# A patch embedding fed by pixels that are laid out feature by feature, without transposes on the chip

### What does this kernel compute?

```python
# X: (128, 3, 224, 224), W: (128, 2352)
patches = X.reshape(B, C, N_PATCHES, PATCH, N_PATCHES, PATCH)
patches = patches.transpose(0, 2, 4, 1, 3, 5).reshape(B, N_PATCHES * N_PATCHES, IN_D)
tokens = jnp.einsum('bpi,hi->bph', patches, W) + b
cls = jnp.broadcast_to(class_token[None, :, :], (B, 1, HID))
tokens = jnp.concatenate([cls, tokens], axis=1)
h = tokens * pos_embed[None, :, :]
h = jnp.concatenate([h, txt], axis=1)     # txt: (128, 77, 128)
...
h = h + attention(layernorm(h))
h = h + experts(layernorm(h))
```

### What was edited?

The host hands over the pixels in another order: for each row of patches, features x patches x images, so that a load brings 128 features on the partitions, and for each the 8 patches of 128 images. 2352 features are 18 chunks of 128 and a rest of 48. The rest of the even patches lies on partitions 0 to 63 and that of the odd ones on 64 to 127, both filled up with zeros. Sorting, transposes and copies are gone; six loads of 512 KB may be on their way instead of three of 448 KB; the sums of a row lie in one of two pairs of banks, which the rows use in turn; even patches go to the first bank of a pair, odd ones to the second. The diff without the buffers and the layout by the host:

```diff
-ROWS = 4
-KC = ROWS * PATCH
-STRIPS = PATCH // ROWS
-CHUNKS = CH * STRIPS
-X_RING = 3
-T_RING = 3
+FEATURES = CH * PATCH * PATCH
+CHUNKS = FEATURES // 128
+REST = FEATURES - CHUNKS * 128
+X_RING = 6
+ACC_SETS = 2
...
             with sp.Fori(0, GRID) as gy:
                 for k in range(CHUNKS):
 
-                    sp.wait_ge(sorted_, gy * CHUNKS + (k + 1))
-                    sp.dma_start(xbuf[:, k % X_RING].rearrange("p r w -> p (r w)"),
-                                 x_v[:, k // STRIPS, gy, k % STRIPS, :]).then_inc(x_in[k % X_RING], 16)
+                    sp.wait_ge(x_used, gy * CHUNKS + (k + 1))
+                    sp.dma_start(xbuf[:, k % X_RING].rearrange("p g b -> p (g b)"),
+                                 x_main[gy, k]).then_inc(x_in[k % X_RING], 16)
+                    if k == 0:
+                        sp.wait_ge(acc_done, gy + 1)
+                        sp.dma_start(rest.rearrange("p g b -> p (g b)"), x_rest[gy]).then_inc(rest_in, 16)
...
-            act.sem_inc(act_copied, T_RING)
             with act.Fori(0, GRID) as gy:
 
+                act.wait_ge(acc_read, gy + ACC_SETS)
                 act.dma_start(posb[:, bass.ds(gy * GRID + 1, GRID), :],
                               pos_v[:, bass.ds(gy * GRID + 1, GRID), :]).then_inc(row_in, 16)
                 act.dma_start(m.h[:, bass.ds(gy * TXT_ROW + N_IMG_TOK, TXT_ROW), :],
                               txt[:, bass.ds(gy * TXT_ROW, TXT_ROW), :]).then_inc(row_in, 16)
-                for k in range(CHUNKS):
-                    n = gy * CHUNKS + k
-
-                    act.wait_ge(transposed, n * 2 + (X_CREDIT + 2))
-
-                    act.wait_ge(chunk_done, n + 1)
-                    nc.scalar.activation(xT[0:KC, k % T_RING, HALF:GRID, :],
-                                         blocks_of(tp[:, 2 * (k % T_RING) + 1, :], HALF), ACT.Copy).then_inc(act_copied, 1)
...
-            pe.sem_inc(transposed, X_CREDIT)
-            pe.sem_inc(chunk_done, T_RING)
-            pe.wait_ge(ident_made, 2)
-            pe.wait_ge(const_in, N_CONST)
-
-            def transposes(gy, k, half):
-                n = gy * CHUNKS + k
-
-                pe.wait_ge([dve_copied, act_copied][half], n + 1)
-                for g in range(HALF):
-                    gx = HALF * half + g
-                    last = pe.transpose(tp[:, 2 * (k % T_RING) + half, g * P:(g + 1) * P],
-                                        xsort[:, k % X_RING, gx, :], m.ident[:, :])
-                last.then_inc(transposed, 1)
-
-            def products(gy, k):
-                n = gy * CHUNKS + k
-
-                pe.wait_ge(dve_copied, n + 1 + T_RING)
-                pe.wait_ge(act_copied, n + 1 + T_RING)
-                for g in range(GRID):
-                    last = pe.matmul(acc[:, g // HALF, (g % HALF) * D:(g % HALF + 1) * D],
-                                     xT[0:KC, k % T_RING, g, :], wT[:, k, :], start=False,
-                                     stop=(k == CHUNKS - 1 and g % HALF == HALF - 1), skip_group_check=True)
-                last.then_inc(chunk_done, 1)
-
-            with pe.Fori(0, GRID) as gy:
+            pe.sem_inc(x_used, X_RING)
+            pe.sem_inc(acc_done, 1)
+            pe.wait_ge(ident_made, 1)
+            pe.wait_ge(bias_in, N_CONST)
+            pe.wait_ge(const_in, 16 * W_PIECES)
+
+            def row(gy, u):
 
                 pe.wait_ge(acc_read, gy + 1)
                 for b in range(2):
-                    pe.matmul(acc[:, b, :], ones, bias4, start=True, stop=False, skip_group_check=True)
+                    pe.matmul(acc[:, u, b, :], ones, bias4, start=True, stop=False, skip_group_check=True)
                 for k in range(CHUNKS):
-
-                    pe.wait_ge(sorted_, gy * CHUNKS + (k + 1 + X_RING))
-                    transposes(gy, k, 0)
-                    transposes(gy, k, 1)
-                    if k >= PRODUCT_LAG:
-                        products(gy, k - PRODUCT_LAG)
-                for k in range(CHUNKS - PRODUCT_LAG, CHUNKS):
-                    products(gy, k)
+                    pe.wait_ge(x_in[k % X_RING], (gy * (CHUNKS // X_RING) + (k // X_RING + 1)) * 16)
+                    for g in range(GRID):
+                        last = pe.matmul(acc[:, u, g % 2, g // 2 * D:(g // 2 + 1) * D], xbuf[:, k % X_RING, g, :],
+                                         wT[:, k, :], start=False, stop=False, skip_group_check=True)
+                    last.then_inc(x_used, 1)
+                pe.wait_ge(rest_in, gy * 16 + 16)
+                for g in range(GRID):
+                    part = slice(P // 2 * (g % 2), P // 2 * (g % 2 + 1))
+                    last = pe.matmul(acc[:, u, g % 2, g // 2 * D:(g // 2 + 1) * D], rest[part, g // 2, :],
+                                     wT[part, CHUNKS, :], start=False, stop=(g // 2 == HALF - 1), skip_group_check=True)
+                last.then_inc(acc_done, 1)
+
+            with pe.Fori(0, GRID // ACC_SETS) as pair:
+                for u in range(ACC_SETS):
+                    row(pair * ACC_SETS + u, u)
 
         @block.vector
         def _(dve):
-            dve.sem_inc(sorted_, X_RING)
-            dve.sem_inc(dve_copied, T_RING)
-            dve.sem_inc(acc_read, 1)
-
-            def sort(gy, k):
-                n = gy * CHUNKS + k
-                dve.wait_ge(x_in[k % X_RING], (gy * (CHUNKS // X_RING) + (k // X_RING + 1)) * 16)
-
-                dve.wait_ge(transposed, n * 2 + 2)
-                dve.tensor_copy(xsort[:, k % X_RING].rearrange("p g (r w) -> p g r w", w=PATCH),
-                                xbuf[:, k % X_RING].rearrange("p r (g w) -> p g r w", w=PATCH)).then_inc(sorted_, 1)
+            dve.sem_inc(acc_read, ACC_SETS)
 
             def text_statistics(gy, i):
 
                 at = gy * TXT_ROW + (N_IMG_TOK + i * TXT_PIECE)
                 group_statistics(dve, m, [(at, TXT_PIECE)], stat_step, (gy * (TXT_PIECES + 1) + i) * 3, gate)
 
-            with dve.Fori(0, GRID) as gy:
-                for k in range(SORT_AHEAD):
-                    sort(gy, k)
-                for k in range(CHUNKS):
-                    n = gy * CHUNKS + k
-                    if k + SORT_AHEAD < CHUNKS:
-                        sort(gy, k + SORT_AHEAD)
-
-                    dve.wait_ge(transposed, n * 2 + (X_CREDIT + 1))
-                    dve.wait_ge(chunk_done, n + 1)
-                    dve.tensor_copy(xT[0:KC, k % T_RING, 0:HALF, :],
-                                    blocks_of(tp[:, 2 * (k % T_RING), :], HALF)).then_inc(dve_copied, 1)
-                    if k in TXT_AT:
-                        if k == TXT_AT[0]:
-                            dve.wait_ge(row_in, gy * 32 + 32)
-                        text_statistics(gy, TXT_AT.index(k))
-
-                dve.wait_ge(chunk_done, gy * CHUNKS + CHUNKS + T_RING)
+            def row(gy, u):
+                dve.wait_ge(row_in, gy * 32 + 32)
+                for i in range(TXT_PIECES):
+                    text_statistics(gy, i)
+
+                dve.wait_ge(acc_done, gy + 2)
+                at = gy * GRID + 1
+                pairs = [ap[:, bass.ds(at, GRID), :].rearrange("p (g b) d -> p b g d", b=2) for ap in (m.h, posb)]
                 for b in range(2):
-                    at = gy * GRID + (1 + HALF * b)
-                    last = dve.tensor_tensor(m.h[:, bass.ds(at, HALF), :], blocks_of(acc[:, b, :], HALF),
-                                             posb[:, bass.ds(at, HALF), :], ALU.mult)
+                    last = dve.tensor_tensor(pairs[0][:, b], blocks_of(acc[:, u, b, :], HALF), pairs[1][:, b], ALU.mult)
                 last.then_inc(acc_read, 1)
...
+            with dve.Fori(0, GRID // ACC_SETS) as pair:
+                for u in range(ACC_SETS):
+                    row(pair * ACC_SETS + u, u)
```

More of the change, by code:

```diff
@@ L39 @@
 SCALE = float(D) ** -0.5
-ROWS = 4
-KC = ROWS * PATCH
-STRIPS = PATCH // ROWS
-CHUNKS = CH * STRIPS
-X_RING = 3
-T_RING = 3
+FEATURES = CH * PATCH * PATCH
[3 more added lines that the diff above has]
+ACC_SETS = 2
 HALF = GRID // 2
-PRODUCT_LAG = 2
-SORT_AHEAD = 2
 TXT_AT = (4, 9, 14)
@@ L130, in bcast_last, with build_embed @@
     return ap.unsqueeze(2).to_broadcast([ap.shape[0], ap.shape[1], n])
-def build_embed(nc, m, x, txt, tok_wT, tok_b, cls, pos, attn_w, alpha, beta, wqT, bq, keysT):
+def build_embed(nc, m, x_main, x_rest, txt, tok_wT, tok_b, cls, pos, attn_w, alpha, beta, wqT, bq, keysT):
     with ExitStack() as ctx:
[L138 to L143, removed]
+        (bias_in, const_in, pos_in, row_in, weights_in, zeroed, ident_made, rest_in, x_used,
+         acc_done, acc_read, cls_made, stat_step, gate) = new_semaphores(
+            nc, ctx, "e", "bias_in const_in pos_in row_in weights_in zeroed ident_made rest_in x_used "
+            "acc_done acc_read cls_made stat_step gate")
         x_in = [ctx.enter_context(nc.semaphore(f"e_x_in{i}")) for i in range(X_RING)]
         o = 0
[L147 to L153, removed]
```

(76 more changed lines are left out.)

### What did one profiled run look like?

One profiled execution on the slowest core, in us unless ns is written; L12 is line 12 of the kernel. 1 busy time (PEld: TensorE's weight loads), 2 busy tenths in 40 slices (PEclk: granted clock), 3 DMA queues, 4 the chain that ended last, 5 costly groups with the idle time before them and its releaser, 6 DMA issues.

```text
span 8831.4 us, 200729 instructions
## 1 busy us (share of the span) xinstructions
PE 7217.1 (82%) x60401; PEld 6762.2 (77%) x60401; DVE 6529.7 (74%) x33049; ACT 4551.6 (52%) x13754; POOL 6042.7 (68%) x6332
## 2 busy tenths in 40 slices
PE   8976688888888888888888888888888888888864
PEld 8964687887877877877877877877877877877863
DVE  4568777777777777777778777778778778777863
ACT  2243465565565565565565555555555555555542
POOL 0043677777777777777777777777777777777777
PEclk9999787887887887887887887888888888888875
DMA  5522576676676676675676676666666666666753
GB/s 184 168 98 81 167 227 189 216 224 186 214 223 187 212 223 187 215 222 186 215 223 187 215 220 187 219 218 190 219 215 192 215 215 193 215 215 190 223 162 100
DMA packets 599462, 1729.82 MB, mean 196 GB/s; under 512 B 132148, under 2 KB 175800, under 8 KB 598200
## 3 DMA queue, kind: packets, MB, share of 16 engines
q1 hardware_dynamic: 251712, 876.85, 30.8%
q0 software_dynamic: 294912, 805.70, 30.2%
q10 hardware_dynamic: 51688, 33.67, 1.3%
HBM read 1678.47 MB, written 18.61 MB: 192 GB/s over the span
## 4 chain that ended last, share of the span: by engine, by line
PE 57%; DVE 15%; ACT 8%; issue 7%; POOL 3%; ACTq 0%; DVEq 0%; DMA 0%; POOLq 0%
PE ps L1189 16%; PE ps L1174 12%; PE ps L1213 12%; PE ps L1203 10%; DVE big L1379 5%; PE ps L1155 3%; POOL big L990 3%; PE ps L1145 3%; ACT scratch L1080 2%; DVE scratch L1284 2%; ACT big L1055 2%; DVE big L1400 2%; ACT scratch L1007 2%; ACT scratch L1063 2%; DVE scratch L1279 1%
## 5 line engine op out<-in xcount | busy, mean ns | idle before, releaser
L990 POOL DMA_INDIRECT big<-in_table,scratch x6144 | 5851.4, 952 | 2099.7 <-issue 1921.8
L1189 PE MATMUL ps<-scratch 64*128 64x128 f32 x11776 | 1467.5, 422 | 667.6 <-DVE big L1379 555.5
L1189 PEld LDWEIGHTS ps<-scratch 64*128 64x128 f32 x11776 | 1277.4, 312 | 853.0 <-issue 757.2
L1400 DVE CUSTOM_DVE_ANT_0 big<-big,scratch 128x128 f32<-128x128 f32 x6144 | 1370.9, 287 | 706.7 <-DMA big<-in_table,scratch 706.7
L1080 ACT ACTIVATE scratch<-ident,scratch 128x128 f32<-128x128 f32 x6144 | 1874.3, 392 | 22.7 <-PE ps L1213 11.7
L1213 PE MATMUL ps<-big,scratch 128*128 128x128 f32 x12288 | 1641.1, 291 | 145.3 <-ACT scratch L1080 124.7
L1174 PE MATMUL ps<-scratch,big 128*128 128x128 f32 x11776 | 1504.4, 282 | 248.3 <-ACT big L1055 160.8
L1213 PEld LDWEIGHTS ps<-big,scratch 128*128 128x128 f32 x12288 | 1563.0, 206 | 165.9 <-ACT scratch L1080 124.3
L1174 PEld LDWEIGHTS ps<-scratch,big 128*128 128x128 f32 x11776 | 1401.1, 195 | 320.1 <-ACT big L1055 205.5
L1063 ACT ACTIVATE scratch<-scratch 128x128 f32<-128x128 f32 x2944 | 930.0, 390 | 1063.2 <-DVE scratch L1366 1063.2
L1379 DVE TENSOR_TENSOR big<-big,ps 128x512 f32<-128x512 f32 x1472 | 946.1, 684 | 657.1 <-PE ps L1189 656.9
(11 more groups left out here) (108 smaller groups left out, 5826.7 us busy)
## 6 DMA issues: line engine op xcount, KB each, us to landing
big<-in_down_t SPq DMA_DIRECT2D x736, 512.0 KB
big<-in_up_t SPq DMA_DIRECT2D x736, 512.0 KB
big<-in_table,scratch POOLq DMA_INDIRECT x6144
big<-in_x SPq DMA_DIRECT2D x168, 448.0 KB, 3.9
scratch<-hmid ACTq DMA_DIRECT2D x188, 64.0 KB
out_h<-scratch ACTq DMA_DIRECT2D x142, 64.0 KB
big<-scratch SPq DMA_DIRECT2D x35, 256.0 KB, 2.3
scratch<-big SPq DMA_DIRECT2D x35, 256.0 KB, 2.3
```

Of the source, the lines that this page charges most:

```text
L990: pool.indirect_dma_start(out=rows[:, k, :], out_offset=None, in_=table, in_offset=bass.IndirectOffsetOnAxis(ap=experts[w.buf][:, k:k + 1] ...
L1189: last = pe.matmul(work_ps[(2 * c + side) % G_BANKS][:, i, :], hot1[c % HOT_BUFS][part, i * EXP:(i + 1) * EXP], hot2[c % HOT_BUFS][part, i ...
L1400: last = dve.tensor_tensor_reduce(row, row, xn[w.buf], 1.0, 0.0, ALU.mult, ALU.add, x[:, k:k + 1])
```

### How long did it take before?

| what | before |
|---|---|
| median of 3 runs | 8834.55 us (8831.14 to 8836.3) |
| the profiled execution | 8833.32 us, span 8831.4 us |
| granted TensorE clock, mean | 0.844 |
| TensorE busy, 0 to 538 us | 489.37 us, clock 0.95 |
| VectorE busy, 0 to 538 us | 269.60 us |
| ScalarE busy, 0 to 538 us | 111.23 us |
| DMA engines, 0 to 538 us | 0.54 busy, 166 GB/s |

### What happened to the run time?

The edit saved 2.2% of the run time.

| what | before | after |
|---|---|---|
| median | 8835.42 us (8831.14 to 8843.15, 4 runs) | 8644.98 us (8640.31 to 8649.67, 4 runs) |
| ratio, 95% interval | 1 | 0.9781 (0.9769 to 0.9793) |
| the profiled execution, its span | 8833.32 us, 8831.4 us | 8649.67 us, 8647.9 us |
| TensorE's last record of the embedding ends | 527.5 us | 334.9 us |
| TensorE busy up to there | 489.37 us | 298.56 us |

The account below looks back on a forecast made before the run. TensorE was taken to bound the embedding: 16 us start + 314 us products and bias + 20 us waits + 11 us last statistics = 361 us against about 540 us, a gain of 179 us: 8655 us, between 8625 and 8705.

Parts of the forecast that it names:

- Sorting and copies are off the path: Embedding: VectorE's sorting and both engines' copies leave with the transposes, but are not on the path TensorE bounds; no gain counted.
- The products and the bias, 314 us forecast: Embedding on TensorE: 1216 products at 0.243 us, half-row ones included, 296 us, plus 32 bias records, 18 us; 39 us a row.
- The transfers at 307 GB/s, 35 us a row, close behind TensorE: Embedding loads: about 10.8 MB a row at 307 GB/s of busy time, 35 us against TensorE's 39 us a row.
- The start: Start of the embedding: waits for 1.2 MB of weights behind 3 MB of chunks, 16 us by the same rate.
- 2.5 us of waiting at each row's start, 20 us in all: Row starts: only the first chunk lies ready; five chunks, positions and text come together, adding 2.5 us a row, 20 us.
- Transfers that set the pace, about 8730 us: Embedding alternative: transfers at 217 GB/s set the pace, 50 us a row, kernel about 8730 us; no separate chance given.
- A starved TensorE that loses its clock throughout, about 8970 us: Embedding: TensorE starved at row starts, products twice as long throughout, 8970 us; called very unlikely, slower overall given 0.02.

### Why was the prediction right, and which of its terms were not?

The forecast was 8655 us, within 8625 to 8705; 8645 us were measured, a gain of 190.4 us where 179 were forecast. The main cause is that TensorE, which set the pace of the embedding before and after, is busy 190.8 us less: 489.37 us before, 298.56 us after, because 1344 transposes and some of the products are gone. Its idle time is almost the same (38.1 and 36.3 us), but only by chance: 24.6 us of waits for VectorE, 13.2 for the sorting and 11.4 for the reading of the sums, gave way to 23.9 us of waits for pixels. Two changes undone one at a time show the parts. With 1344 unread transposes put back, and no sorting and no copies, TensorE was busy 144.3 us longer and 131.6 us of the gain were gone. With chunks of 112 features instead of 128, without transposes, it was busy 43.9 us longer and 41 us of the gain were gone. Together that is 188.2 of the 190.8 us. These busy times take in the clock: at its lower level (0.50, which is 1.2 GHz) TensorE was busy for 40.1 us before, in seven stretches behind the starts of seven rows of patches, and for 12.8 us after, in three. Half of such a time is lost, so some 14 of the 190.8 us are clock rather than work, an estimate from these two figures.

Step by step:

- **Sorting and copies are off the path.** Right for the copies, and not wholly for the sorting: TensorE waited 13.2 us for it before, which the profile of the kernel before shows, and 11.4 us for the reading of the sums. With transposes alone put back, without sorting and with two sets of sums, the first wait was gone and the second 5.1 us. That kernel comes within 59 us of the kernel before, and the fewer products account for 41 us of these. The other 18 us fit TensorE's idle time, 38.1 us before and 21.4 us there.
- **The products and the bias, 314 us forecast.** Mis-sized: the whole products, those of the rest and the bias took 273.2 + 9.3 + 17.6 = 300.1 us. The forecast priced a whole product at 0.243 us, from the profile of the kernel before, where the granted clock was 0.95 and products alternate with transposes; after, at 0.98, it is 0.237 us, which makes 7 us of the 14. The forecast read 289 us of products and 169 us of transposes as if each ran in turn, but with the 15.8 us of bias they sum up to 473.8 us, while TensorE was busy for 430.4 us: the busy times of groups that alternate overlap. Another 6 us are the rest, the 48 features of a patch that fill no chunk of 128: the forecast gave its 64 products the full price, 15.6 us, but they took 9.3 us. Eight of them end within 1.16 us, eight whole ones within 2.05 us: products on the two halves of the rows of TensorE's array run side by side. The Trainium skill, "TensorE: Matmul & The Clock Gate", section "Part 3: Packing small matmuls — row/col tiling", says that matmuls on distinct groups of rows run concurrently; by that rule the pairs should take about half, and the trace agrees (1.16 against 2.05 us, or 0.89 against 1.78 us without the 0.27 us of the last record).
- **The transfers at 307 GB/s, 35 us a row, close behind TensorE.** Wrong: the rate was worked out as moved bytes by busy share, 166 / 0.54, and this is no ceiling. With many loads on their way the transfers of the changed kernel moved 414 GB/s (10 to 14 us) and 409 GB/s (64 to 68 us), which makes 26 us of a row's 10.8 MB. A busy engine is not one that moves all it can. The start was put at 16 us by the same rate, which for 4.4 MB gives 14 us; the first matmul began at 12.5 us. The Trainium skill, "DMA: Bandwidth & Descriptors", section "Where 436 GB/s comes from", puts the sixteen ports into SBUF at 435 GB/s; by that ceiling a row would take about 25 us (an estimate from the page's figure), and the measured 414 GB/s stay just under it. By the same section a core's share of the memory's rate, about 358 GB/s, binds for such loads; the measured 414 GB/s lie above it, and here the measurement decides.
- **2.5 us of waiting at each row's start, 20 us in all.** Right in size, in part by luck: 23.9 us were measured, but the 2.5 us were not worked out from the landing times of 4 to 5 us that they were put down to. The mechanism was named as two things together, the queue's stop and the positions and text that come at the same moment, and the runs show that it takes both: with two buffers for the load of the rest, so that the queue does not stop, the waits were 2.2 us; with the positions and text seven chunks later and the stop as it is, 5.5 us. In both, TensorE ended the embedding over 23 us earlier than in the changed kernel, at 309.1 and 311.5 us instead of 334.9 us.
- **Transfers that set the pace, about 8730 us.** Did not come about: from the second row of patches on, the fourth chunk of a row was the last that came late. (With 50 us a row in place of the matmuls and waits, the forecast's own terms add up to about 8720 us.)
- **A starved TensorE that loses its clock throughout, about 8970 us.** The clock fell only for moments: in the second row of patches, behind the longest waits, between 58 and 68 us, the granted clock was 0.85 and 0.73 in two stretches of 4 us (2.4 GHz for one part of them and the lower level, 1.2 GHz, for the other) and 1.00 again behind them. By (1 - 0.85) x 4 + (1 - 0.73) x 4 that cost 1.7 us of full speed. Over the embedding the mean was 0.98, against 0.95 before. It was 0.98 too in the two kernels in which the waits for pixels fell to 2.2 and 5.5 us, so the mean shows no clock lost by these waits.

The errors had different signs: 14 us too much for the matmuls, 3.5 us too much for the start, 4 us too little for the waits. Together that is 13.5 us too much, near the 10 us by which the forecast lies above the measured time; that it lies so close is in part this cancelling.

### What carries over to other kernels?

When the engine that sets the pace also rearranges data, look for a layout from the host in which the rearranging is not needed, and count the gain as that engine's time; work on other engines counts only as far as that engine waits for it (here 13.2 us for the sorting and nothing for the copies). Fill the contraction: a product over 112 rows cost TensorE as much as one over 128. And a single buffer for a small remainder can stop the queue that feeds everything else: give the remainder two buffers, or keep other loads out of the moment at which the ring refills; here either gave about 25 us more.

### What did the runs show of the hardware that was not expected?

The clock also falls where TensorE does not pause. The first rows are from the changed kernel with a second buffer for the load of the rest, by stretches of 4 us: the length, the busy time of TensorE, of its weight loads, of VectorE, ScalarE and GpSimd, then the granted clock, the DMA share and GB/s. A row of patches ends near 90 us with the products on half the rows of the array, and the next begins with the bias matmuls, which read one partition:

```profile
86.00:90.00 4.00, 4.00 (x43) 3.88 (x43) 0.00 (x0) 0.00 (x0) 0.00 (x0) 1.00 0.97 351
90.00:94.00 4.00, 4.00 (x24) 2.63 (x21) 2.94 (x11) 0.00 (x0) 0.00 (x0) 0.86 0.73 282
94.00:98.00 4.00, 4.00 (x28) 4.00 (x28) 0.82 (x9) 0.00 (x0) 0.00 (x0) 0.71 0.77 248
98.00:102.00 4.00, 4.00 (x38) 4.00 (x38) 1.72 (x10) 0.00 (x0) 0.00 (x0) 1.00 0.87 293
```

TensorE is busy for all 4.00 us of each, and yet the granted clock falls to 0.71 behind the boundary between the rows of patches. With 21 chunks of 112 features, without products on half the rows, it falls in the same place, again with TensorE busy throughout; the bias matmuls ran there from 64.36 to 66.34 us:

```profile
64.00:68.00 4.00, 4.00 (x20) 2.63 (x19) 2.92 (x10) 0.00 (x0) 0.00 (x0) 0.89 0.60 196
68.00:72.00 4.00, 4.00 (x26) 3.91 (x26) 0.93 (x10) 0.00 (x0) 0.00 (x0) 0.68 1.03 283
```

In the changed kernel, a like fall follows the longest waits for pixels:

```profile
62.00:66.00 4.00, 2.05 (x16) 1.86 (x16) 0.00 (x0) 0.00 (x0) 0.00 (x0) 1.00 1.01 392
66.00:70.00 4.00, 1.89 (x11) 1.89 (x12) 1.02 (x7) 0.00 (x0) 0.00 (x0) 0.85 1.02 419
70.00:74.00 4.00, 4.00 (x29) 4.00 (x28) 2.47 (x15) 0.00 (x0) 0.00 (x0) 0.73 0.59 199
74.00:78.00 4.00, 4.00 (x39) 4.00 (x38) 0.00 (x0) 0.00 (x0) 0.00 (x0) 1.00 0.73 242
```

So the products on half the rows are not needed for the fall. The bias matmuls may be what it falls for; no run took them away, so that stays open.

The rate of the queue that loads the pixels (bytes by the share of time in which its packets were on their way) differed more with the shape of a load than with its order in DRAM: 306 GB/s before, for 128 partitions of 3.5 KB, 321 with the same lines from one block, 365 in the changed kernel, for 128 partitions of 4 KB (77.60 MB in 60.7% of 350 us), but 266 for 112 partitions of 4 KB (78.92 MB in 77.1% of 385 us, a second load of half a chunk in each row included). What makes the last so slow was not tried.
